# The last add of an attention and mixture-of-experts layer: x is added to the gated product on GpSimd instead of VectorE

**Trace summary.** One profiled execution on the slowest core, in us unless ns is written; L12 is line 12 of the kernel. 1 busy time (PEld: TensorE's weight loads), 2 busy tenths in 40 slices (PEclk: granted clock), 3 DMA queues, 4 the chain that ended last, 5 costly groups with the idle time before them and its releaser, 6 DMA issues. The chain is left out here.

```text
span 964.7 us, 27023 instructions
## 1 busy us (share of the span) xinstructions
PE 849.0 (88%) x9802; PEld 543.9 (56%) x9803; DVE 669.2 (69%) x1356; ACT 638.9 (66%) x1170; POOL 414.7 (43%) x349
## 2 busy tenths in 40 slices
PE   1787744799999999999999996998999999999984
PEld 0354421344444444444444434877888888888874
DVE  6898899899999999999999701333344334343258
ACT  2597833599999999999999974432444444444466
POOL 1000022757779999029999990121222222222300
PEclk9899965699999999999999977999999999999997
DMA  9268889545664662346663323655422222222195
GB/s 254 98 221 249 255 255 205 160 118 160 164 162 102 167 167 63 69 134 139 152 155 101 101 56 77 187 157 148 70 70 65 71 65 65 65 65 65 55 324 199
DMA packets 217756, 131.58 MB, mean 136 GB/s; under 512 B 166848, under 2 KB 197568, under 8 KB 217664
## 3 DMA queue, kind: packets, MB, share of 16 engines
q1 hardware_dynamic: 201344, 84.63, 36.1%
q0 software_dynamic: 13104, 40.95, 13.1%
q10 hardware_dynamic: 3216, 4.72, 2.0%
HBM read 52.89 MB, written 50.11 MB: 107 GB/s over the span
## 5 line engine op out<-in xcount | busy, mean ns | idle before, releaser
L766 ACT ACTIVATE probs<-psum,scales 128x512 f32<-128x512 f32 (+2 forms) x640 | 365.6, 662 | 31.2 <-PE psum L1018 15.2
L779 DVE TENSOR_REDUCE row_max<-psum 128x1 f32<-128x512 f32 (+3 forms) x640 | 364.2, 630 | 10.8 <-PE psum L999 6.7
L995 PE MATMUL psum<-kT,qz 64*128 64x512 f16 (+3 forms) x768 | 212.1, 347 | 24.9 <-DVE row_max L779 17.8
L1386 PE MATMUL psum<-xgT,w_all 128*128 128x256 f16 x1872 | 214.0, 275 | 12.4 <-DMA xgT<-xg_d 7.6
L1014 PE MATMUL psum<-qz,kT 64*128 64x512 f16 (+3 forms) x768 | 211.1, 335 | 12.1 <-ACT probs L766 5.2
L1386 PEld LDWEIGHTS psum<-xgT,w_all 128*128 x1872 | 183.6, 98 | 36.7 <-issue 13.7
L1052 PE MATMUL psum<-probs,vt 128*32 128x256 f32 (+1 forms) x2560 | 194.6, 377 | 0.6 <-ACT probs L766 0.6
L1260 POOL DMA_INDIRECT y_d<-ysb,row_of x78 | 74.9, 961 | 261.2 <-issue 178.7
L1014 PEld LDWEIGHTS psum<-qz,kT 64*128 64x128 f16 x768 | 70.1, 94 | 148.1 <-ACT probs L766 92.5
L1331 DVE SCALAR_TENSOR_TENSOR hf<-psum,escale,sil 128x512 f32<-128x512 f32 x78 | 58.6, 751 | 115.6 <-ACT sil L1274 113.7
L1280 ACT ACTIVATE hh<-hf 128x512 f16<-128x512 f32 x78 | 49.1, 629 | 95.6 <-DVE hf L1331 95.6
(11 more groups left out here) (173 smaller groups left out, 1310.5 us busy)
## 6 DMA issues: line engine op xcount, KB each, us to landing
qk_d<-probs SPq DMA_DIRECT2D x32, 512.0 KB, 3.2
w_all<-y_d SPq DMA_DIRECT2D x32, 256.0 KB, 5.2
stage<-in_w1t POOLq DMA_DIRECT2D x13, 512.0 KB, 4.4
stage<-in_w3t POOLq DMA_DIRECT2D x13, 512.0 KB, 4.4
stage<-in_w2t POOLq DMA_DIRECT2D x13, 512.0 KB, 4.7
v_d<-probs SPq DMA_DIRECT2D x32, 136.0 KB, 2.9
vt<-v_d SPq DMA_DIRECT2D x16, 272.0 KB, 4.0
w_all<-in_x SPq DMA_DIRECT2D x4, 1024.0 KB, 8.4
```

The lines of the kernel that those rows point to most:

```text
L766: act.activation(to, unit_view(SLOT["S", g, k], heads, hi - lo), ACT.Exp, scale=score_scale).then_inc(s_taken, 1)
L779: dve.tensor_reduce(row_max[:, 1 - c, place(heads[0]):place(heads[-1]) + 1, i], view, AX, ALU.max).then_inc(m_taken, 1)
L995: m = pe.matmul(ps[:, n * w:end], qz[b][r, h // 2, i * P:(i + 1) * P], kT[b][r, h // 2, k0:k0 + w], start=True, stop=not masked)
L1386: m = pe.matmul(ps[:, c % 2 * B2:(c % 2 + 1) * B2], w_all[:, e, part, at:at + P], xgT[:, b, xo + k, :], start=k_ == 0, stop=k_ == 5)
```

**Starting point.**

- time, median of 3 runs: 962.65 us
- the profiled execution, its own time: 966.81 us
- its span: 964.7 us
- busy in the span: PE, DVE, ACT, POOL: 849.0, 669.2, 638.9, 414.7 us
- stretch 926 to 936 us: DVE busy, ACT busy, DMA: 9.05 us, 9.61 us, 351 GB/s
- stretch 936 to 946 us: DVE busy, ACT busy, DMA: 7.43 us, 5.63 us, 339 GB/s
- stretch 946 to 956 us: DVE busy, ACT busy, DMA: 9.08 us, 7.50 us, 204 GB/s
- stretch 956 to 964.7 us: DVE busy, ACT busy, DMA: 5.90 us, 2.66 us, 130 GB/s

**Computes.**

```python
xn = _layernorm(x, axis=-1)
s = attention(xn, Wqkv, Wout)          # ends in ... @ Wout.T
g = _silu(experts(xn, gate_w, w1, w2, w3))   # two experts per token, weighted by their gates
x = x + s * g
return x
```

**Patch.** VectorE no longer adds x in the ending. GpSimd does it, pair by pair, after its scatters: it waits for x, for the product of the pair, and for the store that frees the place in the ring `r2`. VectorE writes the product of pair t over that of pair t-2, so it now waits until GpSimd has added pair t-2.

```diff
@@ gpsimd
             walk(pool, step)
+            pool.wait_ge(x_in, 64)
+            for t in range(PAIRS):
+                pool.wait_ge(r1_done, t + 1)
+                if t >= OUT_RING:
+                    pool.wait_ge(outs[t % OUT_RING], 16 * (t // OUT_RING))
+                pool.tensor_tensor(r2[:, t % OUT_RING], r1[:, t % 2], xs[:, 2 * t:2 * t + 2], ALU.add).then_inc(r2_done, 1)
@@ vector
-            dve.wait_ge(x_in, 64)
             for n in range(PAIRS + 1):
@@
                     dve.wait_ge(g_done, t + 1)
+                    if t >= 2:
+                        dve.wait_ge(r2_done, t - 1)
                     dve.tensor_tensor(r1[:, t % 2].rearrange("p j d -> p (j d)"), ps_s[t % S_RING], sg[:, t % 2].rearrange("p j d -> p (j d)"), ALU.mult).then_inc(r1_done, 1)
                 if n < PAIRS:
                     gated(n, 1)
-                if t >= 0:
-                    dve.wait_ge(r1_done, t + 1)
-                    if t >= OUT_RING:
-                        dve.wait_ge(outs[t % OUT_RING], 16 * (t // OUT_RING))
-                    dve.tensor_tensor(r2[:, t % OUT_RING], r1[:, t % 2], xs[:, 2 * t:2 * t + 2], ALU.add).then_inc(r2_done, 1)
```

**After the run.** Change in run time: +0.5%.

The changed kernel took 967.45 us (median of 20 runs, 963.13 to 979.18); the kernel before took 962.74 us (median of 20 runs beside them, 957.63 to 977.62). The ratio is 1.005 with a 95% interval of 1.003 to 1.007: about 5 us slower.

What follows compares the result with a forecast made beforehand. VectorE was taken to set the ending's pace, and without the add a loop between ScalarE and VectorE. Terms of -1.4, -1.8 and +0.6 us summed to -2.6 us, giving 960.0 us, range 956.5 to 964.5 us.

Steps and rivals of the forecast that it cites:

- the wait for the first store: Ending, add of pair 4: the stall moves to GpSimd, VectorE's product of pair 6 begins at 939.8 instead of 941.6, saving 1.8 us.
- the nine pairs: Pairs after the stall in the ending: 0.15 us saved a pair, 1.4 us at most, perhaps nothing.
- a slower last add: End of the ending: the last add on GpSimd takes 1.27 instead of 0.69 us, 0.6 us longer to the end.
- a loop of silu: Late in the ending, between ScalarE and VectorE: without the add, silu, product and half gate take 1.84 us a pair.
- a rival in which the two engines disturb each other: GpSimd and VectorE memory accesses: an add takes 2.4 us, 16 end at 965.1, time 965.7 us; no chance of its own.
- 1.27 was the estimate: GpSimd's add of 512 columns, estimated from 384 columns in 1.00 us and 768 in 1.82, well under the pace.

**Why the prediction was wrong.**

The forecast was 960.0 us, 2.6 us faster than before. It added up 1.8 us gained from the wait for the first store, which moves to GpSimd, 1.4 us gained in the nine pairs behind that wait, where VectorE has one operation less, and 0.6 us lost on a slower last add. The change is slower, by a ratio of 1.005 (1.003 to 1.007), about 5 us of 963. The ending, from its first load to the end of the span, took 52.4 us instead of 47.9: the wait for the first store gave 1.5 us, the nine pairs cost 1.3 us, the last add cost 0.6 us, and 4.0 us stand behind the last store (each rounded).

**The main cause is GpSimd's drain at the end of the stage.** A drain is the instruction with which an engine closes a stage before it reports to the barrier, at which all engines wait for each other. GpSimd scatters the experts' results by indirect DMAs before the ending, and its drain ends 6.4 us after its last instruction. Before, it ran from 913 to 922 us, while the last scatters and the first loads of the ending were on their way, and the barrier at the end cost 0.2 us. With an add on GpSimd in the last pair, the drain begins with that add, at 964.76 us, and ends at 972.51 us; the last store has landed at 968.23 us, and the core waits 4.2 us. With VectorE keeping all adds and GpSimd only setting one column to zero after the last product, the core waited 3.6 us and the ending grew from 47.9 to 50.8 us. With all adds on GpSimd but an additional drain right behind the scatters, the closing drain took 1.38 us instead of 7.75 and the ending fell from 52.4 to 48.0 us. The step of the forecast that failed is its end: it let the path close with the last add and its store. The 0.6 us that it gave to them were right (from the start of the last product to the landing of the last store it is 4.2 us instead of 3.6); behind them stood 4 us at the barrier that the forecast did not have.

**The second cost took the gain that was forecast.** The forecast counted on a loop of silu (on ScalarE), product and half of the gating (VectorE's operation that adds the second expert row with its gate, in two halves): 1.84 us a pair instead of 1.99. Late in the ending a pair took 2.40 us, because half of the gating took 1.48 us instead of 0.47 while GpSimd added. The loop itself was sized rightly: with GpSimd setting 1536 columns to zero for 1.38 us in the place of the add, nothing read by it, the gating took 0.48 us and the late pairs began 1.83 to 1.84 us apart. With the additional drain behind the scatters as well, the ending took 45.2 us, 2.7 us less than before, where the forecast had 2.6. So the step that failed here is one the forecast's sum took at nothing: that VectorE and GpSimd work beside each other without a price.

That 2.7 and 2.6 agree so closely is partly luck. The nine pairs gained 1.6 us in that run, but only three of them came 0.15 us closer together. The pairs in the middle stayed 2.0 us apart, where GpSimd waits for a store to free its place in the ring, and 1.0 us came from one pair that took 3.01 us before, when VectorE had waited for ScalarE, and 2.01 us in that run; the forecast did not look at that pair.

The forecast had named a rival in which the two engines disturb each other, but put it on the wrong engine: GpSimd's add was to take 2.4 us, for a time of 965.7 us. The add took 1.38 to 1.48 us where a gating was under way as it began, and 1.26 us alone (1.27 was the estimate); the one that waited was VectorE. That this rival's time came nearer to the measured 967.45 us is luck as well: with the stretched gating but the drain taken early, the ending took 48.0 us, no more than before.

The Trainium skill states the stretched gating's rule in "SBUF — State Buffer", section "Who interferes with whom": "A DVE instruction with two SBUF inputs contends with a GpSimd instruction that reads SBUF, not with one that only writes it". The trace agrees on both halves, with 1.48 us beside the add and 0.48 us beside the setting to zero. VectorE's product, which has one of its inputs in PSUM, was not stretched: it took its 0.69 us at 952.39 us, in the middle of an add that ran from 952.12 to 953.39.

**The stall was judged rightly.** The forecast had the wait for the first store move from VectorE's add of pair 4 to GpSimd's, so that VectorE gets on to pair 6 earlier. The wait did move (3.16 us ahead of GpSimd's add of pair 4), and the product of pair 6 came 943.61 - 920.36 = 23.2 us into the ending instead of 941.59 - 916.87 = 24.7 us: 1.5 us gained, where 1.8 were forecast. The nine pairs behind it then took 20.4 us instead of 19.1, where a gain of up to 1.4 was forecast, and that gave it back.

What is shown and what is not: that the closing drain is short once an earlier drain has been taken, and that the gating is stretched beside an add that reads but not beside a setting to zero that only writes, is shown by runs. What the drain does in its 6.4 us is not shown. That it belongs to the scatters is inferred from what GpSimd had done in this stage before the additional drain; no run without scatters was made, and the number of indirect DMAs alone does not set it, for the stage ahead, with 78 indirect and 39 plain DMAs of GpSimd's, closed with a drain of 4.40 us. The ratios of the runs with one cost taken away have intervals of about 0.3% to each side; what each cost is worth is read from one trace of each.

**What to carry to other kernels.**

Before work is moved to an idle engine, look at what that engine does at the end of the stage and when: GpSimd, which had issued indirect DMAs and then rested, had its drain for free here, and one instruction behind the last product put that drain at the end of everything. If late work on it is worth while, drain it early in a stretch where it waits anyway, or let it stop early: with the last four adds back on VectorE GpSimd stopped 9.6 us before the last store had landed, and nobody waited for its drain. And VectorE's gating, with both inputs in SBUF, was not free of GpSimd's add, which reads SBUF: the gain of moving work between these two is counted only after the operations that then run side by side have been looked at.

**What the runs showed of the hardware that was not expected.**

- GpSimd's drain ends 6.4 us after its last instruction in the stage with 78 indirect DMAs, whether that instruction is a scatter, an add of 1.26 us or a setting to zero of 0.10 us, and only once: behind a first drain of 8.43 us the second ended 0.1 us after the last add. At the end of the first stage, where GpSimd issues no DMA, its drain took 1.62 us and ended 0.1 us after its last instruction; at the end of the second, with 78 indirect and 39 plain DMAs, it took 4.40 us, all of it behind the last instruction. VectorE's at the end of the ending took 0.73 us before and 0.71 us after.
- A half gating of 256 columns takes 0.47 us alone and up to 1.50 us beside a GpSimd add of 512 columns. Every gating that an add held up ended 0.3 us after that add, so what it lost depends on when it began: in the middle of the ending, where it began late in the add, it took only 0.64 to 0.68 us. Over all runs such an add takes 1.26 to 1.29 us, and 1.37 to 1.54 us where a gating is under way as it begins.
- A wait at the barrier is put down to TensorE's queue (4.2 us) when GpSimd is the one that is late: the views do not count a drain as work. It takes the sequencers' own records to see it.
